# One written order for the first cross attention's groups, shared by all engines

### Which function is being tuned?

```python
q = (x @ w_q).reshape(B, SQ, 16, 64)
k = (cond @ w_k).reshape(B, SKV, 16, 64)
v = (cond @ w_v).reshape(B, SKV, 16, 64)
attn = jnp.einsum('bqhd,bkhd->bhqk', q, k) * 64 ** (-0.5)
attn = jax.nn.softmax(attn, axis=-1)
out = jnp.einsum('bhqk,bkhd->bqhd', attn, v).reshape(B, SQ, 1024)
return out @ w_out + b_out
```

### What does the change do?

The helper that spread units over steps is replaced by one table, `ORDER`, that names every piece of a group in order: M is the next maximum, S a step's scores, V a step's values (V-2 and V-1 are the last two of the group before), and `copy`, `recip`, `norm` and `stat` are work of ScalarE or VectorE. TensorE, VectorE and ScalarE walk the same table. The arithmetic and all waits stay; so do the three banks, the four buffers of exponentials and the lead of 16 maxima.

In a group before, TensorE's order was: S0 M M out1 V-2 V-1, S1 M M q V0, S2 M M M S3 M M sum V1 V2, S4 M M M S5 M M k V3 V4, S6 M M M S7 M M V5 V6, S8 M shift M M S9 M M k V7 V8, S10 M M M S11 M M out0 V9 V10, S12 M M M.

```diff
@@ -667,37 +667,49 @@
     AHEAD = 16
     NP = 4
 
-    def done(g, kt):
-
-        if g < 0:
-            return MX + AHEAD
-        return min(GROUPS * MX, MX * (g + 1) + AHEAD + ((kt + 1) * MX) // NK)
-
-    def units_in(g, kt):
-
-        units = []
-        before = done(g, kt - 1) if kt else done(g - 1, NK - 1)
-        for i in range(before, done(g, kt)):
-            units.append(("max", i))
-            if i % MX == 3 and i > MX:
-                units.append(("shift", i // MX - 1))
-        if done(g, kt) == GROUPS * MX > before:
-            units.append(("shift", GROUPS - 1))
-        if kt == 1 and g + 2 < GROUPS:
-            units.append(("q", g + 2))
-        if kt == 3 and g >= 1:
-            units.append(("sum", g - 1))
-        if kt == 11 and g >= 1:
-            units.append(("out", g - 1, 0))
-        if kt == 0 and g >= 2:
-            units.append(("out", g - 2, 1))
-        if g // 4 + 1 < H // 2 and g % 4 < 2 and kt in (5, 9):
-            units.append(("k", g // 4 + 1, 2 * (g % 4) + kt // 9))
-        return units
+    ORDER = (
+        "M S0 M M S1 M M V-2 V-1 M M S2 M S3 M M M copy recip0 S4 sum recip1 V0 q out1 recip2 V1 V2 V3 M "
+        "M M S5 stat0 recip3 S6 stat1 M M k1 k0 V4 V5 M M norm S7 stat2 S8 stat3 M M V6 V7 M M S9 M M S10 "
+        "M M S11 M V8 V9 M M out0 V10 M M S12 M").split()
+
+    def order_of(g):
+
+        names, i = [], MX * (g + 1) + AHEAD
+        for word in ORDER:
+            kind, at = word.rstrip("-0123456789"), word[len(word.rstrip("-0123456789")):]
+            if kind == "S":
+                names.append(("scores", g * NK + int(at)))
+            elif kind == "V" and g * NK + int(at) >= 0:
+                names.append(("values", g * NK + int(at)))
+            elif kind == "M":
+                if i < GROUPS * MX:
+                    names.append(("max", i))
+                if i % MX == 3 and i > MX and i // MX <= GROUPS:
+                    names.append(("shift", i // MX - 1))
+                i += 1
+            elif kind == "q" and g + 2 < GROUPS:
+                names.append(("q", g + 2))
+            elif kind == "k" and g // 4 + 1 < H // 2 and g % 4 < 2:
+                names.append(("k", g // 4 + 1, 2 * (g % 4) + int(at)))
+            elif kind == "sum" and g >= 1:
+                names.append(("sum", g - 1))
+            elif kind == "out" and at == "0" and g >= 1:
+                names.append(("out", g - 1, 0))
+            elif kind == "out" and at == "1" and g >= 2:
+                names.append(("out", g - 2, 1))
+            elif kind == "recip" and g >= 1:
+                names.append(("recip", g - 1, int(at)))
+            elif kind == "norm" and g >= 1:
+                names.append(("norm", g - 1))
+            elif kind == "copy" and g >= 1:
+                names.append(("copy", g - 1))
+            elif kind == "stat" and g >= GROUPS - 2:
+                names.append(("stat", 4 * (g - GROUPS + 2) + int(at)))
+        return names
 
     first = [("k", 0, r) for r in range(4)] + [("q", 0), ("q", 1)]
     later = [("v", t, a) for t in range(6, NC_) for a in range(2)]
-    for i in range(done(-1, 0)):
+    for i in range(MX + AHEAD):
         first.append(("max", i))
         if i % 3 == 0 and i // 3 < len(later):
             first.append(later[i // 3])
@@ -705,9 +717,10 @@
             first.append(("shift", 0))
     number, count = {}, 0
     last = [("out", GROUPS - 2, 1), ("sum", GROUPS - 1), ("out", GROUPS - 1, 0), ("out", GROUPS - 1, 1)]
-    for name in first + [n for g in range(GROUPS) for kt in range(NK) for n in units_in(g, kt)] + last:
-        number[name] = count
-        count += 1
+    for name in first + [n for g in range(GROUPS) for n in order_of(g)] + last:
+        if name[0] in ("q", "k", "v", "max", "shift", "sum", "out"):
+            number[name] = count
+            count += 1
 
     with ExitStack() as ctx:
         m = Mem(nc, ctx, sems)
@@ -934,16 +947,14 @@
                 pe_.wait_ge(s_set, 5)
                 for name in first:
                     unit(name)
-                for n in range(STEPS):
-                    kt = n % NK
-                    scores(n)
-                    for name in units_in(n // NK, kt):
-                        unit(name)
-                    if kt == 1:
-                        values(n - 1)
-                    elif n and kt % 2 == 1 or n and kt == 0:
-                        values(n - 2)
-                        values(n - 1)
+                for g in range(GROUPS):
+                    for name in order_of(g):
+                        if name[0] == "scores":
+                            scores(name[1])
+                        elif name[0] == "values":
+                            values(name[1])
+                        elif name in number:
+                            unit(name)
                 values(STEPS - 2)
                 values(STEPS - 1)
                 for name in last:
@@ -1026,16 +1037,16 @@
 
                 for name in first:
                     unit(name)
-                for n in range(STEPS):
-                    g, kt = n // NK, n % NK
-                    for name in units_in(g, kt):
-                        unit(name)
-                    if g and 5 <= kt < 9:
-                        reciprocals(g - 1, kt - 5)
-                    elif g and kt == 9:
-                        normalise(g - 1)
-                    if g >= GROUPS - 2 and kt < 4:
-                        statistics(4 * (g - GROUPS + 2) + kt)
+                for g in range(GROUPS):
+                    for name in order_of(g):
+                        if name[0] == "recip":
+                            reciprocals(name[1], name[2])
+                        elif name[0] == "norm":
+                            normalise(name[1])
+                        elif name[0] == "stat":
+                            statistics(name[1])
+                        else:
+                            unit(name)
                 unit(last[0])
                 for i in range(4):
                     reciprocals(GROUPS - 1, i)
@@ -1089,15 +1100,16 @@
                         wait_filled(act, name)
                         emptied(nc.scalar.activation(v_all[0:r, t, a * 512:(a + 1) * 512], bank(name)[0:r, :], ACT.Copy),
                                 name)
-                for n in range(STEPS):
-                    exponentials(n)
-                    for name in units_in(n // NK, n % NK):
-                        if name[0] in ("q", "k"):
+                for g in range(GROUPS):
+                    for name in order_of(g):
+                        if name[0] == "scores":
+                            exponentials(name[1])
+                        elif name[0] in ("q", "k"):
                             high(name)
                         elif name[0] == "sum":
                             sums(name)
-                    if n and n % NK == 0:
-                        copy_out(n // NK - 1)
+                        elif name[0] == "copy":
+                            copy_out(name[1])
                 copy_out(GROUPS - 1)
                 sums(("sum", GROUPS - 1))
```

### Where does the old version spend its time?

How to read it: one execution, slowest core, us unless ns; L and a number is a source line. 1 busy time by engine, 2 the same in 40 slices (tenths; PEclk the granted TensorE clock), 3 DMA queues, 4 the chain that set the end, 5 groups by cost and what they waited for, 6 DMA issues and landing times. The chain is left out here.

```text
span 3459.0 us, 62575 instructions
## 1 busy us (share of the span) xinstructions
PE 3138.3 (91%) x24201; PEld 1810.0 (52%) x24201; DVE 2354.6 (68%) x4987; ACT 1708.5 (49%) x2102; POOL 1731.8 (50%) x1163
## 2 busy tenths in 40 slices
PE   7999999989999999999999953958989999999797
PEld 3666666644555555555555523846654434444346
DVE  5999999945655665566656556156429978888518
ACT  3888888823434444444444441222234656666641
POOL 5999999814777777777777831322460000000012
PEclk9999999989999999999999976988997999999898
DMA  2000000020000000000000054730021111120101
GB/s 70 6 2 2 2 2 2 26 55 1 4 1 4 1 4 4 1 4 1 4 1 1 1 160 136 239 86 1 1 43 18 18 18 18 18 26 10 33 1 37
DMA packets 65530, 91.51 MB, mean 26 GB/s; under 512 B 9586, under 2 KB 55539, under 8 KB 64371
## 3 DMA queue, kind: packets, MB, share of 16 engines
q1 hardware_dynamic: 61682, 83.17, 9.5%
q0 software_dynamic: 3072, 4.34, 0.7%
q10 hardware_dynamic: 512, 0.26, 0.0%
HBM read 62.34 MB, written 10.65 MB: 21 GB/s over the span
## 5 line engine op out<-in xcount | busy, mean ns | idle before, releaser
L969 DVE TENSOR_REDUCE x0hm<-x0pM 128x1 f32<-128x400 f32 (+1 forms) x1024 | 520.8, 563 | 378.3 <-PE x0pM L871 378.2
L434 POOL TENSOR_SCALAR rows<-rows,mb 128x1024 bf16<-128x1024 bf16 x512 | 567.5, 1119 | 98.1 <-DVE mb L382 98.1
L376 DVE TENSOR_SCALAR_CACHE_REDUCE rows<-pS 128x1024 bf16<-128x1024 f32 x512 | 605.8, 1209 | 2.0 <-PE pS L312 1.5
L445 ACT ACTIVATE prT<-pP 128x1024 bf16<-128x1024 bf16 x512 | 521.9, 1024 | 110.1 <-PE pP L323 92.6
L1433 DVE TENSOR_REDUCE x1hm<-x1pM 128x1 f32<-128x400 f32 (+1 forms) x1024 | 519.1, 567 | 67.4 <-PE x1pM L1319 64.2
L1552 ACT ACTIVATE x1pr<-x1pST 128x1024 f32<-128x1024 f32 (+1 forms) x416 | 403.8, 1022 | 216.1 <-PE x1pST L1371 216.0
L831 POOL TENSOR_TENSOR x0acc<-x0acc,x0pr 128x1024 f32<-128x1024 f32 (+1 forms) x176 | 422.1, 2398 | 110.2 <-ACT x0pr L1080 95.0
L831 POOL TENSOR_TENSOR x0acc<-x0acc,o_nat 128x1024 f32<-128x1024 f32 (+1 forms) x176 | 419.1, 2381 | 72.3 <-ACT o_nat L1080 53.5
L1080 ACT ACTIVATE x0pr<-x0pST 128x1024 f32<-128x1024 f32 (+1 forms) x208 | 212.9, 1024 | 279.6 <-PE x0pST L915 279.6
L1080 ACT ACTIVATE o_nat<-x0pST 128x1024 f32<-128x1024 f32 (+1 forms) x208 | 213.0, 1024 | 278.4 <-PE x0pST L915 278.0
L2666 POOL MEMSET f_tri<- 128x128 f32 x1 | 0.2, 209 | 675.7 <-POOLq L1224 675.7
(11 more groups left out here) (367 smaller groups left out, 5125.2 us busy)
## 6 DMA issues: line engine op xcount, KB each, us to landing
m_w<-in_moe_w1T SPq DMA_DIRECT2D x16, 1024.0 KB
m_w<-in_moe_w2T SPq DMA_DIRECT2D x16, 1024.0 KB, 9.1
acc_d<-m_zero SPq DMA_DIRECT2D x8, 514.0 KB, 9.5
m_acc<-acc_d SPq DMA_DIRECT2D x8, 514.0 KB, 5.6
x1sq<-x1qh SPq DMA_DIRECT2D x32, 128.0 KB, 4.0
x1sk<-x1kh SPq DMA_DIRECT2D x32, 100.1 KB, 3.6
rows_d<-m_xr SPq DMA_DIRECT2D x1, 2176.0 KB, 9.0
g_xN<-in_x SPq DMA_DIRECT2D x1, 2048.0 KB
```

Of the source, the lines that this page charges most:

```text
L376: nc.vector.tensor_scalar(rows[u][:, half * 1024:(half + 1) * 1024], pS[half][:, :], 1.0, None, ALU.mult, ALU.max, accum_out=mx[u][:, half ...
L434: nc.gpsimd.tensor_scalar(r, r, -1.0, mb[u][:, 0:1], ALU.mult, ALU.add).then_inc(s_df, 1)
L445: nc.scalar.activation(prT[u][:, half * 8:(half + 1) * 8, :], pP[half][:, :, :], ACT.Exp, scale=-1.0 / HD ** 0.5).then_inc(s_ex, 1)
L969: emptied(nc.vector.tensor_reduce(hm[g % 2][:, a, t, i % 8 // 2:i % 8 // 2 + 1], bank(name)[:, 0:w], AX.X, ALU.max, negate=True), name)
```

### How fast was the old version?

| | |
|---|---|
| time, median of 3 runs | 3457.3 us (3453.26 to 3458.07) |
| span of the profiled execution | 3459.0 us |
| TensorE busy, whole span | 3138.3 us, 91% |
| VectorE busy, whole span | 2354.6 us, 68% |
| VectorE reductions of the maxima of this stage (L969) | 520.8 us, x1024, 563 ns each |
| ScalarE exponentials (L1080) | x416, 1024 ns each |
| GpSimd additions (L831) | x352, about 2.39 us each |
| from 1200 to 1400 us, inside the stage | TensorE 198.12, VectorE 121.10, ScalarE 81.67, GpSimd 151.99 us busy; granted clock 1.00 |

### What did the forecast say?

TensorE bounds the stage, part of its busy time being hidden waits; 2.5 us of stalls and 0.4 us of fewer changes, less possible losses, counted as 2.5 us a group, 80 us over 32 groups: 3377 us, range 3358 to 3422 us.

### Faster or slower?

Change in run time: -2.5%.

The kernel after took 3369.79 us (median of four runs; 3368.49 to 3373.61) against 3457.69 us for the kernel before: 87.9 us less, ratio 0.9748 with a 95% interval of 0.9735 to 0.9762.

What follows compares the result with a forecast made beforehand.

Steps and rivals of the forecast that it cites:

- Bank waits: TensorE's hidden waits where VectorE's reductions, about 0.5 us each, free three banks too late; five stalls a group go, 2.5 us.
- 5 x 0.5: Runs of two steps and five maxima, five a group, each stall about 0.5 us: 2.5 us of a group's 36.7 us.
- the merged runs: Rival in the follow-ups: joining sum, V0, q, out1, V1 to V3 keeps the gain with maxima dealt evenly, 3370 to 3385 us.
- The cheaper order: Changes between scores and full-height products fall from eight to six a group, some 0.2 us each, giving 0.4 us.
- may take some of it back: Allowance against the 0.4 us a group: longer bunches of scores and odd maxima could cost part; no separate size.
- The rival, GpSimd starved by the long full-height run: 28.7 us of additions plus about 9 us idle exceed 36.7 us; one extra microsecond a group gives 3489 us; slower 0.04.
- Early reciprocals: Reciprocals fall under long full-height runs, when VectorE has no maxima; follow-up rival: without them no gain, no chance given.

### Why was the prediction right on the gain, and which term was mis-sized?

**What it forecast.** 3377 us, in a range of 3358 to 3422 us; the kernel took 3369.79 us. The main cause is the one it named: TensorE, though "busy" 297 of every 300 us, was waiting inside its busy time for PSUM banks that VectorE had not yet emptied of maxima, and the new order spaces the maxima so that it hardly waits. The number that shows it: with each reduction cut to its first 100 columns (253 ns in place of 563) and nothing else altered, the kernel before took 3387.03 us in place of 3457.04, 70.0 us less, while the same cut in the kernel after was worth 7.8 us.

**Bank waits: right mechanism, term too large.** It counted five stalls of 0.5 us, 2.5 us a group. The difference between the groups of the two traces, 36.69 and 34.58 us, is 2.11 us. The step "5 x 0.5" took most of the 0.57 us between a stalled and an unstalled pair as waiting; with short reductions 0.44 us remain of the 0.84 us in a run with five maxima, so that stall is 0.40 us, and the other 0.17 us of the 0.57 us is the odd maximum's slot. Over the five runs of one group the stall is 0.39 to 0.41 us three times and 0.27 and 0.31 us where the values follow, which need no bank. That VectorE slows TensorE merely by reading PSUM is ruled out: in the kernel after it makes eight reductions without a break (568 ns each in the mean, 563 before), and the pairs of maxima beside them still last 0.34 us.

**Placing the maxima, not the merged runs, carries most of it.** With the maxima alone dealt anew in the order before, the kernel took 3396.05 us, 61.0 us less. With the maxima dealt evenly in the order after, it took 3443.58 us, 13.5 us less. The two add up to 74.5 us of the 87.9, so the halves depend on each other: the merged order has runs of three steps, which make more maxima queue unless they are spread. The 61.0 us are not waits alone. The re-dealt order has no odd run, which by the count below saves three slots of 0.18 us a group, an estimated 17 us, and it still waits at some places; the waits are sized by the short reductions, not by this run.

**The cheaper order: mis-sized, the failed step.** The prediction gave 0.4 us a group to fewer changes between scores and full-height products, and held that longer bunches of scores and odd maxima "may take some of it back". With reductions short in both, the order after is 25.0 us ahead, 0.83 us in a group. The odd maxima added to the gain, and the longer bunches did take some back. The rows of the traces divide it like this:

- Odd maxima. Head 0 and head 1 of a pair work in the two halves of the array side by side, so an odd maximum costs as much as a pair: a run of two steps takes 2.42 us with four maxima, 2.59 us with five where no bank waits, and 2.61 us with six (in the run from 1506.10 to 1508.71 of the re-dealt order). The order before had six runs of scores with an odd number of maxima (five with five, one with a single maximum ahead of the shift), so its 32 maxima took 19 slots; the order after has two odd runs and 17 slots. Two slots of 0.18 us are 0.36 us a group.
- Two turnarounds fewer. After scores or maxima the next full-height product starts 0.27 us after the first of the last pair where another pair takes 0.18 us, the first pair of scores after values takes 0.34 us in place of 0.23, and the last four values products of a run take 0.96 us in place of 0.91. Together that is 0.25 us a turnaround, 0.5 us a group.
- Longer bunches. Three times a group a third step of scores follows two others and takes 0.10 us more (0.33 in place of 0.23), because it waits for ScalarE to free a buffer of scores. With short reductions weight loads of scores waited for the exponential 95 times in the order after and 6 times in the order before. That takes back 0.30 us a group, some 10 us of the launch.

The rest, about 0.27 us, lies at least in part in the maxima behind the shift, which in the order before wait for a bank even with short reductions (0.30 us in place of 0.18), and in the merged full-height run. This division is read from the rows and was not tried by a run of its own; that the order is worth 25.0 us is measured.

The Trainium skill, in TensorE: Matmul & The Clock Gate, Part 3, says that matmuls in different row groups of the array run concurrently. This trace agrees: two maxima, one in each half, last 0.34 us together, and one alone lasts 0.34 us too.

**The total.** The prediction added 2.5 and 0.4 us to 2.9 us a group, took off 0.4 us for what might be lost, and came to 80 us. Waits of 2.1 us and order of 0.8 us give the same 2.9 us, so an overestimate and an underestimate cancelled, which is luck. The 0.30 us that the longer bunches took back stand for what it allowed, but they are already inside the 0.8 us. It also found no maximum that waits in the new order; 7.8 us of waits remain.

**The rival, GpSimd starved by the long full-height run,** did not come true. In the kernel after GpSimd waits some 3.5 to 3.8 us a group for ScalarE there and is busy 243.62 us of 300 (223.42 before), and the group still falls to 33.8 us. With four buffers of exponentials its 28.7 us of additions keep up.

**Early reciprocals and both key projections together** are not what gained: most of the gain came with the reciprocals late and the key projections apart. Whether they save the last few microseconds was not tried alone.

### What carries over to other kernels?

When TensorE reads as fully busy, compare equal instructions with equal instructions: the same small matmul at 0.34 us in one place and 0.82 us in another is a wait inside the pipeline. Find the engine that empties its bank, and deal the producers so that no more of them come together than there are banks, with the pairs spread between work that needs no bank, rather than evenly by step. Where two halves of the array work side by side, deal such pieces in even numbers, since an odd one cost a full slot here, 0.18 us. When steps are bunched, count the buffers between them and the next engine as well: with two buffers of scores, each third step in a row cost 0.10 us.

### What did the runs show of the hardware that was not expected?

The product that normalises the output on VectorE, with both operands in SBUF, takes 0.67 us at best, and its median rose from 0.97 us before to 2.21 us after. The timelines of VectorE and GpSimd after:

```profile
1467.01 2.21 DVE L1009 TENSOR_TENSOR x0on<-x0oc,x0rc 128x512 f32<-128x512 f32 x1
1469.14 1.04 DVE L980 TENSOR_REDUCE x0hm<-x0pM 128x1 f32<-128x400 f32 x2
```

```profile
1463.78 2.36 POOL L844 TENSOR_TENSOR x0acc<-x0acc,x0pr 128x1024 f32<-128x1024 f32 x1 [3.81 <-ACT x0pr L1091]
1466.29 5.17 POOL L844 TENSOR_TENSOR x0acc<-x0acc,o_nat 128x1024 f32<-128x1024 f32 x2
```

It starts while GpSimd adds, and ends soon after the change from one addition to the next (the second of the two from 1466.29 starts at 1468.81). The traces show the rule behind it. In the kernel after, 18 of the 32 products start inside an addition, and each ends 0.55 us after that addition does; the other 14 meet none and take 0.68 or 0.69 us. In the order after with the maxima dealt evenly, 14 meet no addition and 16 start together with one. All these 30 take 0.68 to 0.69 us, and it is GpSimd that loses time: an addition that starts with the product takes 2.93 to 2.95 us, where 2.36 is usual. Its timelines of VectorE and GpSimd:

```profile
1509.91 0.68 DVE L1009 TENSOR_TENSOR x0on<-x0oc,x0rc 128x512 f32<-128x512 f32 x1
```

```profile
1507.40 2.36 POOL L844 TENSOR_TENSOR x0acc<-x0acc,x0pr 128x1024 f32<-128x1024 f32 x1 [4.22 <-ACT x0pr L1091]
1509.90 5.45 POOL L844 TENSOR_TENSOR x0acc<-x0acc,o_nat 128x1024 f32<-128x1024 f32 x2
1515.78 4.91 POOL L844 TENSOR_TENSOR x0acc<-x0acc,x0pr 128x1024 f32<-128x1024 f32 x2 [0.43 <-POOL x0acc L844]
```

Two additions take 5.45 us where the product starts with the first of them, and 4.91 us otherwise. So the two engines did not share here: one ran on, and the other waited for it. The Trainium skill, in GPSIMD Engine Reference, section 1, Specifications, says that GpSimd shares its SBUF interfaces with VectorE and contends with instructions that have two SBUF inputs. These rows agree: the product has both inputs in SBUF and is held up inside an addition, while the reductions, which read PSUM, are hardly longer in this kernel than in the one before (568 and 563 ns in the mean).

The reductions behind a late product come late as well. In the kernel after, behind one that ran from 1608.69 to 1610.90, the pair of maxima at 1611.74 lasts 0.62 us, where another pair behind values lasts 0.45 us (1517.97). That is one candidate for the 7.8 us that the kernel after still waits; no run moved the product alone.
